# The next image's group statistics in four pieces over the last value tile, in place of one run of VectorE

**Trace summary.** How to read it: one execution, slowest core, us unless ns; L and a number is a source line. 1 busy time by engine, 2 the same in 40 slices (tenths; PEclk the granted TensorE clock), 3 DMA queues, 4 the chain that set the end, 5 groups by cost and what they waited for, 6 DMA issues and landing times. The chain is left out here.

```text
span 5973.3 us, 264369 instructions
## 1 busy us (share of the span) xinstructions
PE 5170.1 (87%) x107186; PEld 4340.5 (73%) x107186; DVE 3755.0 (63%) x7968; ACT 2913.6 (49%) x6260; POOL 1678.5 (28%) x1682
## 2 busy tenths in 40 slices
PE   0799989888998899888989898989998899978887
PEld 0577767777777777776777677767777777867777
DVE  6665666566656766576656665666567665555655
ACT  0453445344544445344534453445444453467777
POOL 7102620064005600361017300740056003811111
PEclk9899999999999999999999999999999999988988
DMA  5898889887997899788978798889977996699998
GB/s 158 214 254 217 228 218 254 213 222 207 253 240 208 212 238 252 203 216 227 254 206 232 206 255 217 225 212 241 251 205 213 235 250 177 173 275 294 307 295 263
DMA packets 1677458, 1377.17 MB, mean 231 GB/s; under 512 B 1295776, under 2 KB 1474800, under 8 KB 1657200
## 3 DMA queue, kind: packets, MB, share of 16 engines
q1 hardware_dynamic: 1651184, 1266.80, 79.2%
q0 software_dynamic: 25600, 100.67, 5.9%
HBM read 819.34 MB, written 547.90 MB: 229 GB/s over the span
## 5 line engine op out<-in xcount | busy, mean ns | idle before, releaser
L895 PE MATMUL bank<-bands,space 128*128 128x48 f16 x76032 | 2120.0, 184 | 262.3 <-issue 170.3
L895 PEld LDWEIGHTS bank<-bands,space 128*128 128x128 f16 x76032 | 2058.9, 98 | 337.3 <-issue 203.5
L1233 DVE TENSOR_TENSOR space<-bank,space 128x512 f16<-128x512 f32 (+1 forms) x1280 | 810.3, 639 | 610.0 <-ACT space L719 606.4
L719 ACT ACTIVATE space<-bank 128x512 f16<-128x512 f32 (+1 forms) x1280 | 716.9, 560 | 824.8 <-PE bank L880 435.2
L735 ACT ACTIVATE rows_sp<-bank 128x384 f16<-128x384 f32 (+1 forms) x1056 | 497.6, 481 | 914.4 <-PE bank L895 910.2
L1248 DVE TENSOR_TENSOR rows_sp<-bank,rows_sp 128x384 f16<-128x384 f32 (+1 forms) x1056 | 556.4, 544 | 597.3 <-ACT rows_sp L735 590.1
L672 POOL MEMSET space<- 128x384 f32 x8 | 3.3, 418 | 2991.6 <-DVE m L1335 2991.6
L880 PE MATMUL bank<-xa_hi,w 128*128 (+1 forms) x2048 | 629.7, 389 | 100.3 <-DVE xb L1226 69.8
L1618 ACT ACTIVATE mixed_out<-bank,shift,t_sd 128x128 f32<-128x128 f32 x1536 | 556.6, 474 | 172.3 <-PE bank L1600 128.9
L880 PE MATMUL bank<-xb,w 128*128 (+1 forms) x2048 | 625.9, 388 | 3.5 <-issue 3.5
L955 PE MATMUL bank<-m,rows_sp 128*128 128x192 f16 x5120 | 590.1, 249 | 24.7 <-DVE space L1268 16.6
(11 more groups left out here) (154 smaller groups left out, 8438.8 us busy)
## 6 DMA issues: line engine op xcount, KB each, us to landing
y_scratch<-space SPq DMA_DIRECT2D x768, 288.0 KB, 7.6
space<-y_scratch SPq DMA_DIRECT2D x176, 864.0 KB, 6.6
space<-y_scratch SPq DMA_DIRECT2D x88, 1728.0 KB, 7.8
space<-yv_scratch SPq DMA_DIRECT2D x176, 864.0 KB, 4.6
stage<-in_x SPq DMA_DIRECT2D x480, 256.0 KB, 4.2
zin<-z_scratch SPq DMA_DIRECT2D x64, 1536.0 KB, 7.7
out<-mixed_out POOLq DMA_DIRECT2D x64, 1536.0 KB, 9.1
z_scratch<-space SPq DMA_DIRECT2D x168, 576.0 KB, 5.2
```

Of the source, the lines that this page charges most:

```text
L719: nc.scalar.activation(slab[:, :, 0, 1:1 + W], rows(bank[:, 0:nr * W]), ACT.Copy).then_inc(y_hi, 1)
L895: last = nc.tensor.matmul(bank[:, i * BAND:i * BAND + nr * TC], tile[:, g_in + i, dx:dx + W], bands[:, w_low, g_band + i, dx, 0:nr * TC], ...
L1233: nc.vector.tensor_tensor(slab[:, :, 1, 1:1 + W], rows(bank[:, 0:nr * W]), slab[:, :, 0, 1:1 + W], ALU.subtract).then_inc(y_split, 1)
```

**Old kernel.**

| what | value |
|---|---|
| time, median of 3 runs | 5969.12 us (5960.76 to 5972.48) |
| profiled execution, its time and its span | 5974.93 us, 5973.3 us |
| busy: TensorE matmul, VectorE, ScalarE, GpSimd | 87%, 63%, 49%, 28% of the span |
| granted clock of TensorE, 4548 to 4562 us, 4562 to 4576 us, 4576 to 4590 us | 1.00, 0.84, 0.80 |
| idle of TensorE in the last value tile before iteration 9 of image 5 (3923 to 3942 us) | 1.49 us ahead of the channel sums (L967), 4.75 us and 2.53 us ahead of its two transposes (L941) |

**Task.**

```
# layer 0
h   = group_norm(x)                # 32 groups of 6 channels, over an image
qkv = dwconv3x3(w_qkv @ h)         # pointwise, then depthwise
q, k = l2norm(q), l2norm(k)        # over the 128*128 pixels
attn = softmax(q @ k.T * temperature)      # 48 x 48, four heads
x   = x + w_proj @ (attn @ v)
# layer 1
x   = x + wide_conv(group_norm(x)) + bias
```

**Modification.** On VectorE stats_columns moves from ahead of the tile to behind its first z_low, the first half of stats_final becomes stats_variance and goes behind the third value_low, the rest goes behind the first copy_transposed, and normalise_scale behind the second. TensorE makes stats_sums after the second output pair. ScalarE takes the root after the third value_high.

```diff
@@ scalar, v_main @@
                 if last:
-                    value_high(b, it, 1, 0)
-                    z_pair(b, *before(it, 1), 0)
-                    value_high(b, it, 1, 1)
+                    for q in range(2):
+                        value_high(b, it, 1, q)
+                        z_pair(b, *before(it, 1), q)
+                    value_high(b, it, 1, 2)
                     root(b * 2 + 2, GROUPS)
-                    z_pair(b, *before(it, 1), 1)
-                    value_high(b, it, 1, 2)
                     z_pair(b, *before(it, 1), 2)
@@ tensor, v_stats @@
                 output_pair(b, last_t, last_s, 0)
+                value_taps(b, it, 1, 1)
+                output_pair(b, last_t, last_s, 1)
                 pe.wait_ge(y_split, 3 + (b + 1) * UNITS - 1)
                 settled(pe)
                 stats_sums(b + 2, colbs[1])
-                for q in range(1, BANKS_V):
-                    value_taps(b, it, 1, q)
-                    output_pair(b, last_t, last_s, q)
+                value_taps(b, it, 1, 2)
+                output_pair(b, last_t, last_s, 2)
                 pointwise(b, units)
@@ vector @@
-            def stats_final(b, turn_):
+            def stats_variance(b):
                 dve.wait_ge(st_ps, b + 1)
...
                 nc.vector.tensor_scalar(st_v[:, :], st_v[:, :], 0.0, EPS, ALU.max, ALU.add).then_inc(var_made, 1)
+
+            def stats_final(b, turn_):
                 dve.wait_ge(sd_made, turn_)
-
@@ vector, v_stats @@
                 v_tile(b, it, 0, b, v_units(u, 0), [quad(u, 2 * PER + i) for i in range(2)])
-                stats_columns(b + 1, colbs[1])
                 last_t, last_s = before(it, 1)
                 copy_transposed(b, last_t, last_s, 2)
                 value_low(b, it, 1, 0)
                 z_low(b, last_t, last_s, 0)
+                stats_columns(b + 1, colbs[1])
                 value_low(b, it, 1, 1)
-                stats_final(b + 1, b * 2 + 2)
                 z_low(b, last_t, last_s, 1)
                 value_low(b, it, 1, 2)
-                normalise_scale(b + 1, quad((0, 0), 0))
+                stats_variance(b + 1)
                 z_low(b, last_t, last_s, 2)
                 y_low(b, v_units(u, 1))
                 copy_transposed(b, it, 1, 0)
+                stats_final(b + 1, b * 2 + 2)
                 copy_transposed(b, it, 1, 1)
+                normalise_scale(b + 1, quad((0, 0), 0))
                 normalise_lo(b + 1, quad((0, 0), 0))
```

More of the change, by code:

```diff
@@ L1483, in _ @@
             stats_columns(0, colbs[0])
+            stats_variance(0)
             stats_final(0, 1)
```

**Estimate beforehand.** No engine was taken as full: the last value tile is a chain of hand-overs between TensorE, ScalarE and VectorE. 3.8 us later for each of 7 images, 27 us less a few, gave 5993 us, 0.4% slower, range 5966 to 6008 us.

**Effect.** New time over old: 1.0050, so close to no change.

The changed kernel took 5991.32 us (median of 8 runs, 5987.96 to 6014.39), the kernel before 5963.24 us (8 runs, 5949.20 to 5976.46). The ratio is 1.0050 with a 95% interval of 1.0037 to 1.0063: 28 us slower. The forecast was 5993 us, 0.4% above the 5969.12 us that three runs of the kernel before had given.

What follows compares the result with a forecast made beforehand.

Steps and rivals of the forecast that it cites:

- 3.8 us per image: VectorE's half of the next tile's first eviction ends at 3951.1 against 3947.3, delaying TensorE's third taps, for 7 images.
- The late tail: After the third value_low, statistics, normalisation and ScalarE's conversions follow, moving the next tile's first eviction from 3946.22 to 3948.75.
- the scaling: VectorE's normalisation, 2.1 us long, now behind the second copy at the tile's end, finishing at 3946.8.
- The strongest way to a faster kernel: TensorE's 4.75 and 2.53 us waits shrink, clock stays 1.0, 4 us won per image, 5941 us; faster by over 0.2%: 0.16.
- The third value_low: VectorE's third value_low in the last value tile ends at 3937.1, as before.
- the columns 2.8 us: Column statistics on VectorE, put behind the first z_low, take 2.8 us and end at 3933.3.
- the sums and the third taps: TensorE, idle since about 3927, makes both after the columns end at 3933.3, by about 3936.
- the variance: VectorE's variance, 2.0 us, follows the third value_low; with root, z_pair and y_low it ends at 3941.2, 1.0 us later.

**Why the prediction was right, and where two terms cancelled.**

**The main cause.** The column statistics (2.8 us of VectorE) were moved behind the first z_low of the tile, VectorE's half of the first output pair's eviction. That z_low waits for a chain that begins with the landing of the previous z store, about 8 us after its issue. Ahead of it VectorE is idle, and so the columns had cost nothing; behind it they delay TensorE's channel sums, the third taps and all that follows. TensorE's wait ahead of the channel sums grew from 1.49 us to 6.26 us. Moving only the columns in the kernel before, with TensorE's channel sums at their new place, raised its time by a ratio of 1.0071 (1.0048 to 1.0095). Swapping only the columns and that z_low in the changed kernel brought it from 1.0050 (1.0037 to 1.0063) to 1.0007 (0.9989 to 1.0025). These two runs show the cause from both sides.

**Per image and in all.** The prediction took 3.8 us per image, seven times, 27 us. The loss is measured in the traces by the time from VectorE's last full pointwise eviction ahead of the tile to the first value_low of the next tile. It grew from 23.58 to 27.74 us, by 4.16 us per image in the mean (3.14 to 6.13 in single images), 29 us in all, and the medians give 28 us. In the image for which the sum was made, the next tile's first value_low was 3.81 us late. That the forecast of 5993 us met the 5991.32 us this closely is in part luck: over its eight runs the kernel before is 6 us faster than over the three the forecast went by (5969.12 us), and the loss is 4 us greater than the 24 us by which the forecast lay above those.

**The late tail.** The prediction let the columns delay the tile and the moved stats_final and normalisation carry the delay over into the next tile. That chain is in the trace: ScalarE converts the first rows for the next image until 3982.64 and evicts the next tile's first bank at 3982.67, with no idle time between. Up to the third value_low the mean delay is 1.88 us (13.81 to 15.69), and the tail adds 2.28 us behind it (9.77 to 12.05). It is the path of the delay but not its source. With stats_final and the scaling back ahead of the copies, and the columns still late, the time to the next tile was longer (29.13 against 27.74 us), as the store of what y_low finishes (VectorE's half of the tile's last pointwise eviction) then came later and the next tile waited for its landing. With the columns early, and the tail late, it was 1.24 us shorter than in the kernel before: the third value_low came 4.7 us earlier (9.08 against 13.81), which more than pays for a tail that is 3.5 us longer (13.26 against 9.77).

**The waits inside the tile.** The strongest way to a faster kernel was that TensorE's waits of 4.75 and 2.53 us ahead of its two transposes shrink. They did, to none and 1.25 us. But the wait ahead of the channel sums grew from 1.49 to 6.26 us and one of 1.62 us came up ahead of the next transpose, so that together they came to 9.13 us (6.26 + 1.25 + 1.62) after 8.77 us before (1.49 + 4.75 + 2.53). Nor did the clock stay up: behind the long wait the granted clock was 0.50, the 1.2 GHz level. The channel sums took 1.91 us instead of 1.08 and the next taps 2.11 us instead of 1.37: 1.6 us that stand ahead of the third value_low. The Trainium skill, page "TensorE: Matmul & The Clock Gate", section "What's actually happening", says that the array drops to 1.2 GHz when it idles; the trace agrees with that, with 0.50 after a stretch of 5 us without a matmul. The kernel before had its slow matmuls too, two transposes at 0.82 us and the next tile's first taps at 2.13 us behind the wait of 4.75 us. There those taps ended at 3943.42, and ScalarE took their bank only at 3946.22, once a store had landed, so that the slow taps held up nothing of this. What is new is that slow matmuls stand ahead of the third value_low, where all that follows waits for them.

**Two terms were mis-sized and cancelled.** The third value_low was forecast at the same time as before; it came 1.8 us later (15.92 us after the last full pointwise eviction, against 14.14 us). The sum had given the columns 2.8 us, where two of their copies were slower (3.6 us for all of them), and had put the sums and the third taps about 1.2 us too short (2.7 us from the end of the columns to the end of the taps, where 3.9 were measured). Against that, the variance took 0.95 us where 2.0 were forecast, and the scaling 0.99 us where 2.11 were. Both had overlapped GpSimd's work in the kernel before and no longer did. A forecast made from durations of the old place was right in its end only because the errors were opposite.

**What the rest of the change is worth.** With the columns early, the spread of the other pieces saves 1.24 us per image by the trace, about 9 us. The timed ratio of 1.0006 (0.9987 to 1.0024) does not show a gain; whether there is one stays open. Forecasting 0.998 for that kernel was too much. In the image that had been read the saving was 2.35 us, but in the first image 1.5 us were lost. Part of it is eaten on VectorE, where the variance (1.75 against 0.95 us) and the later statistics (3.36 against 2.82 us) overlap GpSimd's work again.

**What to carry to other kernels.**

Before moving work on an engine, look for its idle time and for what ends it. Work ahead of a wait for a DMA's landing is free up to the length of that wait; the same work one instruction behind it is paid in full, and more where a long wait of TensorE leaves slow matmuls behind it (1.6 us here). Splitting a long run is no gain in itself: here a single swap of two neighbours decided between 4.16 us lost and 1.34 us won per image by the traces, a ratio of 1.0050 or of 1.0007 by the timing.

A second wait decided where the work could go instead. In the kernel before, the next tile's first eviction waited for a store that was issued behind y_low and landed about 5 us later, while the row of the timeline named the taps of a bank, and those of the bank in question had ended 2.8 us earlier. Before a wait is put down to what a row names, compare when that work ended.

**What the runs showed of the hardware.**

Some VectorE instructions take a fifth of the time or half of it, depending on what GpSimd does beside them. In all seven images the last instruction of the variance (L1199, 128x32) took 0.86 or 0.87 us in the kernel before and 0.18 us after, and the two scaling passes together 2.11 to 2.20 us before and 0.99 us after. In the image shown here these instructions began at 3932.09 and 3937.19 in the kernel before. GpSimd's timeline there:

```profile
3931.85 1.05 POOL L666 TENSOR_TENSOR space<-space,sq 128x384 f32<-128x384 f32 x1
...
3937.05 0.83 POOL L663 TENSOR_TENSOR sq<-space 128x384 f32<-128x384 f32 x1
3937.84 1.17 POOL L664 TENSOR_TENSOR space<-space 128x384 f32<-128x384 f32 x1
```

And after, where GpSimd is idle from 3978 to 3984, with the scaling at 3979.81 (it is idle too beside the variance instruction at 3973.87):

```profile
3977.98 0.24 POOL L631 MEMSET space<- 128x8 f16 x2
3984.00 0.82 POOL L663 TENSOR_TENSOR sq<-space 128x384 f32<-128x384 f32 x1 [5.78 <-ACT space L753]
```

It works the other way for the columns: with GpSimd busy beside it, the last copy (L1188) took 0.94 us after, against 0.43 us before, when GpSimd stood still. With only the columns moved, the same copy at the same late place took 0.43 us, and GpSimd was idle beside it in all seven images. Not every instruction is touched: the two aggregations took 1.01 and 0.95 us both before, beside an idle GpSimd, and after, beside a busy one.

The end times say more than the lengths. The variance instruction of 0.86 us ended at 3932.95, 0.05 us after the GpSimd instruction that was under way when it began (3931.85 and 1.05 us, so 3932.90). In the kernel with the columns back ahead of the tile it began later in a GpSimd instruction and took 0.70 us in five images, and again ended within 0.05 us of that one's end. In the two others no GpSimd instruction was under way at its start, in one of them one began beside it, and it took 0.18 us. The Trainium skill, page "SBUF — State Buffer", section "Who interferes with whom", says that VectorE instructions in a mode that uses both of its SBUF port pairs contend with GpSimd, that those with two SBUF inputs contend with a GpSimd instruction which reads SBUF, and that whichever comes first holds the shared pair for its whole instruction. The traces agree: 0.86 against 0.18 us and 2.11 against 0.99 us, and an end just behind GpSimd's. Which mode these instructions ran in, no trace here shows. No run varied GpSimd's work alone, so the link is read from the overlap in the traces.
